# Second feed-forward weight kept in bf16 and loaded by SyncE instead of converted from fp8 by GpSimd

**Profile.** How to read it: one execution, slowest core, us unless ns; L and a number is a source line. 1 busy time by engine, 2 the same in 40 slices (tenths; PEclk the granted TensorE clock), 3 DMA queues, 4 the chain that set the end, 5 groups by cost and what they waited for, 6 DMA issues and landing times.

```text
span 8867.0 us, 76778 instructions; the slowest of 8 cores (8836.6 to 8867.0 us)
## 1 busy us (share of the span) xinstructions
PE 6080.1 (69%) x28928; PEld 2851.3 (32%) x28928; DVE 1667.0 (19%) x2539; ACT 1256.4 (14%) x1217; POOL 388.0 (4%) x692
## 2 busy tenths in 40 slices
PE   2720000078697878878887888877887797869787
PEld 1300000033343334333343334333433343334333
DVE  1101201110222012211221122111211122022201
ACT  0045655610001000100010000000000001000100
POOL 0000100000000000000000000000000000000000
PEclk9865555589798989988998899888989898979898
DMA  8988877757434654455444553555356534743464
GB/s 145 169 272 210 219 244 206 212 214 290 180 124 171 269 198 150 180 218 211 169 153 194 233 191 127 215 226 200 114 209 256 199 127 174 296 180 121 174 258 197
DMA packets 234369, 1750.13 MB, mean 197 GB/s; under 512 B 20887, under 2 KB 86552, under 8 KB 94744
## 3 DMA queue, kind: packets, MB, share of 16 engines
q0 software_dynamic: 154368, 1174.45, 37.2%
q1 hardware_dynamic: 61210, 436.53, 14.9%
q10 hardware_dynamic: 18432, 134.23, 4.4%
HBM read 1174.64 MB, written 100.73 MB: 144 GB/s over the span
## 4 chain that ended last, share of the span: by engine, by line
PE 56%; DMA 25%; DVE 7%; issue 6%; ACT 5%; DVEq 0%; ACTq 0%; POOLq 0%; POOL 0%; SPq 0%
PE pa L626 20%; PE pa L459 13%; DMA wpj<-wpj_b 10%; PE pa L727 6%; PE pa L560 5%; PE pt L727 3%; PE pc L727 3%; PE pt L701 3%; DMA wpj_b<-h 2%; DMA wfc_b<-h 2%; DMA h<-wfct 2%; DMA h<-wpjt 2%; ACT h L277 1%; ACT h L331 1%; PE pt L373 1%
## 5 line engine op out<-in xcount | busy, mean ns | idle before, releaser
L626 PE MATMUL pa<-wat,xnT 128*128 128x512 bf16 x8192 | 1799.4, 383 | 789.7 <-DMA wat<-wfc_b 789.4
L459 PE MATMUL pa<-wat,xnT 128*128 128x512 bf16 x6144 | 1349.2, 383 | 152.5 <-DMA wat<-wk_b 54.6
L626 PEld LDWEIGHTS pa<-wat,xnT 128*128 128x128 bf16 x8192 | 807.9, 99 | 1778.3 <-issue 832.0
L727 PE MATMUL pa<-wpj,qv 128*128 128x512 bf16 x4096 | 1079.9, 387 | 175.0 <-DMA wpj<-wpj_b 174.1
L373 PE MATMUL pt<-cid,xn 128*128 128x128 bf16 x1024 | 119.3, 309 | 1133.7 <-ACT xn L602 843.2
L459 PEld LDWEIGHTS pa<-wat,xnT 128*128 128x128 bf16 x6144 | 605.5, 99 | 894.4 <-issue 184.0
L644 DVE BATCH_NORM_STATS2 stH<-h 128x6 f32<-128x512 bf16 x512 | 331.1, 686 | 1690.7 <-ACT h L636 1690.7
L727 PEld LDWEIGHTS pa<-wpj,qv 128*128 128x128 bf16 x4096 | 394.8, 99 | 712.8 <-issue 293.4
L727 PE MATMUL pc<-wpj,kv 128*128 128x512 bf16 x2048 | 621.5, 386 | 0.0
L727 PE MATMUL pt<-wpj,kv 128*128 128x512 bf16 x2048 | 620.5, 385 | 0.0
L701 PE MATMUL pt<-cid,h 128*128 128x128 bf16 x2048 | 256.1, 306 | 506.7 <-DVE qv L710 307.6
(11 more groups left out here) (69 smaller groups left out, 2757.9 us busy)
## 6 DMA issues: line engine op xcount, KB each, us to landing
wat<-wfc_b POOLq DMA_DIRECT2D x256, 2048.0 KB, 7.6
wpj<-wpj_b POOLq DMA_DIRECT2D x256, 2048.0 KB, 7.5
h<-wfct SPq DMA_DIRECT2D x128, 1024.0 KB, 5.3
h<-wpjt SPq DMA_DIRECT2D x128, 1024.0 KB, 5.9
xb<-x SPq DMA_DIRECT2D x32, 1024.0 KB, 12.3
wat<-wk_b SPq DMA_DIRECT2D x32, 1024.0 KB, 9.6
wat<-wk_b ACTq DMA_DIRECT2D x32, 1024.0 KB, 7.2
wat<-wv_b SPq DMA_DIRECT2D x32, 1024.0 KB, 5.3
```

The lines of the kernel that those rows point to most:

```text
L459: tm = emit("pe", lambda e, _sl=sl, _b=b, _d=d, _bk=bank: e.matmul(pa[_bk][:, :], xnT[:, _b * D + _d * 128:_b * D + (_d + 1) * 128], wat_v ...
L626: tm = emit("pe", lambda e, _sl=sl, _gb=gb, _d=d, _bk=bank: e.matmul(pa[_bk][:, :], xqT[:, _gb * D + _d * 128:_gb * D + (_d + 1) * 128], w ...
L727: tok = emit("pe", lambda e, _lb=lb, _dd=dd, _w=wsl, _e=e4, _dp=dprime, _bk=bank: e.matmul(paF_ap(_bk), hqTv(_lb)[:, _dp * 128:(_dp + 1) * ...
```

**Old kernel.**

| | before |
|---|---|
| runs | 8874.85 and 9467.38 us |
| profiled execution | 8868.83 us |
| its span, on the slowest core | 8867.0 us |
| TensorE busy | 6080.1 us (69%) |
| VectorE busy | 1667.0 us (19%) |
| ScalarE busy | 1256.4 us (14%) |
| GpSimd busy | 388.0 us (4%) |
| DMA moved | 1750.13 MB, mean 197 GB/s |
| HBM read | 1174.64 MB |
| granted TensorE clock, every core | 0.837 to 0.838 |

**Reference program.**

```python
def ternarize_weights(w):
    gamma = jnp.mean(jnp.abs(w))
    return jnp.sign(jnp.round(w / (gamma + EPS))) * gamma
...
def bitlinear(x, w):
    xn = layer_norm(x)
    x_hat = xn + jax.lax.stop_gradient(absmax_quant(xn) - xn)
    w_hat = w + jax.lax.stop_gradient(ternarize_weights(w) - w)
    return jnp.einsum('bsd,od->bso', x_hat, w_hat)
h = bitlinear(x, w_fc)                    # 2048 -> 8192
h = jax.nn.gelu(h, approximate=False)
return bitlinear(h, w_proj)               # 8192 -> 2048
...
x = x + _L0_attn_ref(_layernorm(x, axis=-1), ...)
x = x + _L0_ffn_ref(_layernorm(x, axis=-1), ...)
```

**Modification.** The DRAM copy of the ternary second weight is declared bf16 instead of fp8, so neither its store in phase 0 nor its loads in phase F convert; and these loads are issued by SyncE instead of GpSimd. The tile in SBUF is bf16 and 2 MB a slice, as before.

```diff
@@ -158,7 +158,7 @@
-    wpj_b4 = nc.dram_tensor("wpj_b4", [NF // 4, 128, 4 * 2048], FP8).ap()
+    wpj_b4 = nc.dram_tensor("wpj_b4", [NF // 4, 128, 4 * 2048], BF16).ap()
@@ -715,7 +715,7 @@
             for g4 in range(NF // 4):
                 wsl = g4 % 2
-                t_w = dma("pool", s_wpj[wsl], wpj[:, wsl * 8192:(wsl + 1) * 8192],
+                t_w = dma("sp", s_wpj[wsl], wpj[:, wsl * 8192:(wsl + 1) * 8192],
                           wpj_b4[g4], wr=[("wpj", wsl)], deps=[t_p0a, t_p0b])
```

**Estimate beforehand.** It took phase F to be bound by alternating second-weight loads and matmuls, neither fully ahead. Terms of +54, +50, +30 and zero gave +134 us at most; it took +80 on 8869 us, predicting 8950 us, range 8740 to 9120.

**Outcome.** New time over old: 1.0147, so slower.

The kernel became slower: the ratio of its time to that of the kernel before is 1.0147, with a 95% interval of 1.0086 to 1.0208. The profiled execution took 9018.86 us, and its slowest core spans 9017.2 us against 8867.0. The changed kernel is slower beyond the noise; whether by more than 2% the interval leaves open.

A forecast was written before the change was run, and what follows sets the result against it.

The forecast's parts named there:

- loads and matmuls alternate on the path: Phase F projection loop: one load in two is late, so two groups take 15.3 us instead of 13.8.
- The forecast of 7.95 us for the new load: Phase F second-weight load on SyncE: 5.05 + 2.9 = 7.95 us to landing, 0.45 us more than before.
- The term for it: Phase F: every second group waits 0.45 us longer for its load, about 120 waits, +54 us.
- a second megabyte: Second-weight load in phase F: a further megabyte costs about 2.9 us, from GpSimd's 7.5 us load and 4.6 us store.
- The clock: Phase F matmuls after longer waits: a quarter of the waits lose some 1.7 us to slower clock, +50 us.
- The collision at phase E and the x loads: SyncE's queue: later x loads, and second-weight prefetch meeting stores and first loads of the next phase E, +30 us together.
- The store in phase 0: Phase 0: writing the ternary copy unconverted, 64 stores of 6.5 us while ScalarE and VectorE also work, put at zero.
- the discount: Whole kernel: the terms sum to +134 us at most, but the prediction took +80.
- The strongest other side: Phase F: SyncE's load under 6.2 us, all 174 us of waiting vanish, about 8695 us; faster by over 2%: chance 0.12.

**Why the prediction fell short.**

**The main cause.** The time rose by 1.47% (interval 0.86% to 2.08%) because each second-weight load now brings 2 MB of bf16 from HBM instead of 1 MB of fp8, in a loop where one load in two was already late. With the bf16 copy alone, the loads left on GpSimd, the kernel took 1.48% longer than before (0.46% to 2.50%): the mean wait of phase F's matmuls rose from 164 to 272 us, and TensorE's busy time by 53 us in the mean, since after a long wait its matmuls run at half pace for a while. The conversion from fp8 had not been a net cost: for the same 2 MB in SBUF the converting load landed in 7.5 us, the plain one on the same queue in 8.5 to 8.8.

**What the move to SyncE did.** By the same traces it took the wait from 272 to 209 us, through an issue 0.45 us sooner and a least landing of 7.5 or 7.6 instead of 7.8 or 7.9 us. It gave back 38 us at the starts of phase E: on GpSimd the next second-weight load stood behind the output stores and the loads of E in program order, on SyncE it starts when F ends. There the first load of E took 15.0 us instead of 10.5. Held back until E had its weights, the second-weight load left waits of 125 us there instead of 163. The times of the slowest core do not show a gain from the move (1.47% with it, 1.48% without). The Trainium skill, "DMA: Bandwidth & Descriptors", section "Issuing engine by pattern", states that the sync and scalar path is generally the faster one; for equal bytes the landings here agree (at least 7.5 or 7.6 us against 7.8 or 7.9).

**Right: what bounds the loop, and the direction.** The prediction said that loads and matmuls alternate on the path and that a slower load adds to the time at every second group. The chain of the changed kernel shows that alternation, with loads of 7.8 to 10 us. The forecast of 7.95 us for the new load was close to the fastest core (8.0); the others had 8.1 to 8.7. The term for it, 0.45 us at each of 120 waits or 54 us, met 61 on the slowest core and 44 in the mean, and that is partly luck: the median landing grew by 0.5 to 1.2 us instead of 0.45, the sooner issue of 0.45 us was not in the sum, and the waits became more (132 to 159 in the mean) and hardly longer (1.24 to 1.31 us).

**The missing piece of the load's price.** The estimate added 2.9 us for a second megabyte, the difference between the converting 2 MB load and a 1 MB store. But that load reads only 1 MB, so the difference held no price for reading the second, and none for the higher rate at which all cores then read. Between 0.4 and 1.1 us separated the least from the median landing in the changed kernel, and 0.1 or 0.2 with the same 2 MB copied out of SBUF; with seven of sixteen loads left out, the medians of the cores fell from 8.0 to 8.7 to 7.9 to 8.1 us. So part of the excess goes with how much is read from HBM at a time. Whether a core's own loads or those of other cores stand in the way stays open, since both were reduced together. The Trainium skill, "HBM Reference", section "Specifications (TRN2)", states that the two cores of an HBM domain share its bandwidth; no run here shows which cores disturb each other.

**The clock.** The prediction put 50 us on matmuls that run slowly after a long wait. TensorE's busy time grew by 22 us on the slowest core and 18 in the mean: the drop exists, as after one load of 10.05 us, when the granted clock went to 0.69, and costs less than assumed.

**The collision at phase E and the x loads.** These were put at 30 us together; the starts of E alone cost 41 on the slowest core and 38 in the mean. The x loads cost hardly anything: on every core VectorE waits for x once, 35 to 39 us, before as after.

**The store in phase 0.** It was put at zero. The first matmul of F came 15 us later in the mean and 31 on the slowest core. But the cores of one execution differ there by 29 us before and 38 after, and with the same wide stores but a later prefetch cores 0 to 3 reached it 22 us sooner than in the changed kernel. Whether the wider store costs anything stays open; it was not run alone.

**The step that failed.** The prediction added its terms to 134 us, called that the most, and took 80 (0.9%). The measured ratio, put on 8869 us, is 130 us (76 to 184). The lower end does not exclude 80, but the terms do not lead there: the discount was the step that failed, since no row of the profile supported it. The sum itself came out right by errors that cancel. The clock's 50 us were 18 to 22; the starts of E, at 38 to 41, and the way to the first matmul of F, 15 to 31, came out above the 30 and the zero that they had been given; and the load was priced too low, at 7.95 us where it took up to 8.7. The strongest other side, a SyncE load under 6.2 us because nothing converts, had no row behind it; the least landing was 7.5.

**What to carry to other kernels.**

Price a converting load by what it reads as well as by what it writes. Here the narrow copy in DRAM was worth more than the conversion cost, and more than the faster queue that a plain load could use. When a DMA moves to another engine's queue, look at what stood ahead of it in program order; that order may have kept a prefetch away from a stretch where other transfers are urgent. And when the terms of a sum rest on rows, forecast the sum; a discount needs a row of its own.

**What the runs showed of the hardware.**

- For the same 2 MB into SBUF on GpSimd's queue, 1 MB of fp8 read and converted landed in 7.2 or 7.3 us at least and 7.5 in the median, 2 MB of bf16 read plainly in 7.8 or 7.9 and 8.5 to 8.8.
- A 2 MB copy from SBUF to SBUF was slower than one from HBM at its best, 8.3 against 7.5 or 7.6 us, but nearly constant (median 8.4 or 8.5).
- After TensorE had waited 3.37 us for a load, its granted clock was 0.69 for the next 10 us, and four matmuls took 1.86 us instead of 1.02.
